# A macaron transformer layer on eight cores: first rows loaded ahead, casts re-spread, and most transposes made by transfers instead of TensorE

**Profiler page.** How to read it: one execution, slowest core, us unless ns; L and a number is a source line. 1 busy time by engine, 2 the same in 40 slices (tenths; PEclk the granted TensorE clock), 3 DMA queues, 4 the chain that set the end, 5 groups by cost and what they waited for, 6 DMA issues and landing times.

```text
span 1822.3 us, 31070 instructions; the slowest of 8 cores (1818.0 to 1822.3 us)
## 1 busy us (share of the span) xinstructions
PE 1783.2 (98%) x9872; PEld 866.1 (48%) x9872; DVE 776.2 (43%) x1697; ACT 504.7 (28%) x1110; POOL 187.1 (10%) x354
## 2 busy tenths in 40 slices
PE   4999999999999999999999999999999999999999
PEld 2444444444455445554454554455554444444444
DVE  4444115511677345656554423556443120441331
ACT  2221002202454246442332531244352131010110
POOL 2111101100011130104000000300000210000000
PEclk9999999999999999999999999999999999999999
DMA  8999986999999953446445644643454464554643
GB/s 201 240 197 192 191 197 147 204 192 190 212 184 190 185 169 124 143 130 166 139 140 141 191 144 142 170 139 128 134 180 148 143 177 156 169 156 152 197 158 107
DMA packets 111802, 303.64 MB, mean 167 GB/s; under 512 B 39200, under 2 KB 39328, under 8 KB 111648
## 3 DMA queue, kind: packets, MB, share of 16 engines
q1 hardware_dynamic: 99120, 256.50, 46.3%
q0 software_dynamic: 12240, 44.11, 18.7%
q10 hardware_dynamic: 288, 1.05, 0.2%
HBM read 311.12 MB, written 52.43 MB: 200 GB/s over the span
## 4 chain that ended last, share of the span: by engine, by line
PE 94%; DMA 2%; DVE 1%; issue 1%; ACT 1%; POOL 0%; DVEq 0%; ACTq 0%; SPq 0%; POOLq 0%
PE d_ps L838 35%; PE d_ps L878 31%; PE d_ps L855 18%; PE a_ps L950 2%; PE d_ps L950 2%; DMA ring<-gu_b 2%; PE a_ps L478 1%; PE a_ps L439 1%; PE a_ps L525 1%; DMA x_tm<-xin 1%; PE a_ps L440 1%; ACT ftm L457 0%; PE a_ps L332 0%; PE a_ps L490 0%; PE a_ps L551 0%
## 5 line engine op out<-in xcount | busy, mean ns | idle before, releaser
L878 PE MATMUL d_ps<-ring,big 128*128 128x512 bf16 x2176 | 487.3, 379 | 0.8 <-DVE th_t L1131 0.7
L878 PEld LDWEIGHTS d_ps<-ring,big 128*128 128x128 bf16 x2176 | 206.9, 98 | 233.5 <-issue 2.3
L1017 ACT ACTIVATE th_t<-d_ps 128x512 f32<-128x512 f32 x192 | 115.2, 600 | 597.3 <-PE d_ps L838 597.3
L838 PE MATMUL d_ps<-fmX,ring 128*128 128x512 bf16 x1152 | 265.1, 381 | 4.3 <-DMA ring<-gu_b 2.9
L838 PE MATMUL d_ps<-fmZ,ring 128*128 128x512 bf16 x1152 | 255.6, 379 | 0.0
L1131 DVE SCALAR_TENSOR_TENSOR th_t<-th_t,d_ps 128x512 f32<-128x512 f32 x192 | 131.7, 686 | 230.4 <-ACT th_t L1017 230.3
L457 ACT ACTIVATE ftm<-a_ps,nmax 128x128 bf16<-128x128 f32 x512 | 146.1, 369 | 236.5 <-DVE nmax L447 236.5
L838 PEld LDWEIGHTS d_ps<-fmZ,ring 128*128 128x128 bf16 x1152 | 110.8, 98 | 126.6
L838 PE MATMUL d_ps<-fmY,ring 128*128 128x512 bf16 x768 | 169.2, 379 | 1.4 <-ACT fmY L341 1.4
L838 PEld LDWEIGHTS d_ps<-fmX,ring 128*128 128x128 bf16 x1152 | 109.2, 98 | 126.0 <-issue 7.5
L855 PE MATMUL d_ps<-fmX,ring 128*128 128x512 bf16 x640 | 144.3, 379 | 0.0
(11 more groups left out here) (89 smaller groups left out, 1499.9 us busy)
## 6 DMA issues: line engine op xcount, KB each, us to landing
ring<-gu_b SPq DMA_DIRECT2D x144, 512.0 KB, 3.6
ring<-w_b SPq DMA_DIRECT2D x128, 512.0 KB, 3.6
ring<-d_b SPq DMA_DIRECT2D x72, 512.0 KB, 3.7
w_b<-w_f POOLq DMA_DIRECT2D x32, 512.0 KB, 11.0
ring<-gu_i POOLq DMA_DIRECT2D x24, 512.0 KB, 16.3
gu_b<-ring SPq DMA_DIRECT2D x24, 512.0 KB, 16.6
ring<-q_b SPq DMA_DIRECT2D x16, 512.0 KB, 6.2
ring<-k_b SPq DMA_DIRECT2D x16, 512.0 KB, 5.9
```

Of the source, the lines that this page charges most:

```text
L838: r = e.matmul(d_ps[bank][:, :], ring[:, so + g * 1024 + k * 128:so + g * 1024 + (k + 1) * 128], xT[:, k * 512:(k + 1) * 512], start=(k == ...
L878: r = e.matmul(d_ps[t][:, :], lhs[:, o:o + 128], ring[:, so + i * 512:so + (i + 1) * 512], start=(s == 0 and i == 0), stop=(s == n_slots - ...
L1017: e.activation(th_t[:, (n % 2) * 512:(n % 2 + 1) * 512], d_ps[2 * (n % 2)][:, :], AF.Tanh, scale=TANH_SC).then_inc(s_tanh, 1)
```

**Starting point.**

- median of 3 runs: 1826.13 us (1824.95 to 1828.0)
- profiled execution, its own time: 1823.83 us
- its span on the slowest core: 1822.3 us
- spans of the 8 cores: 1818.0 to 1822.3 us
- TensorE matmul busy: 1783.2 us (98%), 9872 instructions
- VectorE busy: 776.2 us (43%)
- ScalarE busy: 504.7 us (28%)
- GpSimd busy: 187.1 us (10%)
- DMA moved: 303.64 MB, mean 167 GB/s
- granted TensorE clock: 1.0 on every core
- chain that ended last: TensorE 94%, DMA 2%, VectorE 1%, ScalarE 1%

**Computes.**

```python
# batch x: (8, 2048, 1024); per batch element
x = x + 0.5 * ffn(layernorm(x))          # gate and up 1024 -> 3072, silu, down; int weights
x = x + attn_layer(layernorm(x))
x = x + 0.5 * ffn(layernorm(x))

def attn_layer(a):                        # 16 heads of 64, 128 random features
    qp, kp = phi(a @ Wq * s, omega), phi(a @ Wk * s, omega)
    # phi: exp(z - max(z)) / sqrt(128) + 1e-6, z = q @ omega.T - 0.5 |q|^2
    # causal linear attention: running sums S_kv += k v^T, s_k += k
    attn = concat_heads(qp @ S_kv / (qp @ s_k + 1e-6)) @ Wo
    h = gamma * norm(a + attn, eps=1e6) + beta          # the inner norm
    return relu(h @ W1 + b1) @ W2 + b2                   # 1024 -> 4096 -> 1024
```

**Modification.** The change has four parts. The first four row tiles are loaded in halves by SyncE and ScalarE, and the first weight loads, the later rows and the first stores wait for them; GpSimd takes the first four `rstd` between its first loads. The casting pieces are spread otherwise over the first 36 slots, the second pass and the attention of block 0. The transposes of the inner norm (all blocks), of the attention outputs (all blocks) and of the features (blocks 1 to 3) become DMA_TRANSPOSE transfers from SyncE; ScalarE then applies gamma and beta in place, and no longer copies features or outputs there. For blocks 1 to 3 scores and outputs stand one item later, and the windows of ticks over which the attention of the blocks is spread are 74, 68, 138 and 96 where they were 80, 72, 144 and 104.

```diff
+FX_BLOCK = 1
...
+        WINDOW = ((74, 84), (68, 136), (138, 184), (96, 268))
...
+                e.wait_ge(s_x[b * 4 + j], 32 if b == 0 else 16)
...
-        def pe_i_tick(e, b, k):
-            if k in (5, 6, 7, 8):
-                j = k - 5
-                e.wait_ge(s_ixf, 4 * b + j + 1)
-                for f in range(8):
-                    o = (f % 2) * 512 + j * 128
-                    r = e.transpose(a_bf[f // 2][:, o:o + 128],
-                                    itm_of(b)[:, 8192 + j * 1024 + f * 128:
-                                              8192 + j * 1024 + (f + 1) * 128], ident[:, :])
-                r.then_inc(s_itr, 1)
+        def sp_i_transpose(e, b, j):
+            e.wait_ge(s_ixf, 4 * b + j + 1)
+            if j == 0:
+                e.wait_ge(*((s_up, 96), (s_wo, 32), (s_wo, 48), (s_wo, 64))[b])
+            e.dma_start(c_buf[b][:, :].rearrange("p (k t) -> p k t", k=8)
+                        [:, :, j * 128:(j + 1) * 128],
+                        itm_of(b)[:, 8192 + j * 1024:8192 + (j + 1) * 1024],
+                        transpose=True).then_inc(s_ixb, 16)
         def act_i_tick(e, b, k):
             if k in (9, 10, 11, 12):
-                e.wait_ge(s_itr, 4 * (b + 1))
+                e.wait_ge(s_ixb, 64 * (b + 1))
                 for f in (2 * k - 18, 2 * k - 17):
                     e.activation(c_buf[b][:, f * 512:(f + 1) * 512],
-                                 a_bf[f // 2][:, (f % 2) * 512:(f % 2 + 1) * 512], AF.Identity,
+                                 c_buf[b][:, f * 512:(f + 1) * 512], AF.Identity,
                                  bias=gbc[:, 8 + f:9 + f],
                                  scale=gbc[:, f:f + 1]).then_inc(s_iev, 1)
...
+        FX = 32 * FX_BLOCK
+        def depth(b):
+            return 3 if b < FX_BLOCK else 4
...
             e.wait_ge(s_rm, t + 1)
             if t >= 3:
                 e.wait_ge(s_dlt, t - 2)
+            if t >= FX + 3:
+                e.wait_ge(s_fxb[(t - 3) % 4], 16 * ((t - 3 - FX) // 4 + 1))
...
+        def sp_ftr(e, t):
+            o = (t % 3) * 512
+            e.wait_ge(s_feat, t + 1)
+            e.wait_ge(s_o, t - 3)
+            e.dma_start(ffm[:, (t % 4) * 512:(t % 4 + 1) * 512]
+                        .rearrange("p (k t) -> p k t", k=4),
+                        ftm[:, o:o + 512], transpose=True).then_inc(s_fxb[t % 4], 16)
...
         def pe_scores(e, t):
             o = (t % 4) * 512
-            e.wait_ge(s_fme, t + 1)
+            if t < FX:
+                e.wait_ge(s_fme, t + 1)
+            else:
+                e.wait_ge(s_fxb[t % 4], 16 * ((t - FX) // 4 + 1))
...
-                e.wait_ge(s_otr, g - 1)
+                e.wait_ge(s_oxb[g % 2], 16 * (g // 2))
...
-        def pe_otr(e, g):
-            o = (g % 2) * 512
+        def sp_o_transpose(e, g):
+            b, c, k0 = g // 8, (g // 2) % 4, 4 * (g % 2)
             e.wait_ge(s_scl, 4 * g + 4)
-            e.wait_ge(s_fme, 32 * (g // 8) + min(4 * (g % 8) + 7, 32))
-            for j in range(4):
-                r = e.transpose(T_BF[:, 512 + j * 128:512 + (j + 1) * 128],
-                                aotm[:, o + j * 128:o + (j + 1) * 128], ident[:, :])
-            r.then_inc(s_otr, 1)
-        def act_oev(e, g):
-            b, c, k0 = g // 8, (g // 2) % 4, 4 * (g % 2)
-            e.wait_ge(s_otr, g + 1)
             if g % 8 == 0:
                 e.wait_ge(*((s_up, 72), (s_wo, 16), (s_v, 48), (s_v, 64))[b])
-            e.copy(o_buf[b][:, :].rearrange("p (k t) -> p k t", k=8)
-                   [:, k0:k0 + 4, c * 128:(c + 1) * 128],
-                   T_BF[:, 512:1024].rearrange("p (k t) -> p k t", k=4)).then_inc(s_oev, 1)
+            e.dma_start(o_buf[b][:, :].rearrange("p (k t) -> p k t", k=8)
+                        [:, k0:k0 + 4, c * 128:(c + 1) * 128],
+                        aotm[:, (g % 2) * 512:(g % 2 + 1) * 512],
+                        transpose=True).then_inc(s_oxb[g % 2], 16)
...
         def pe_attn(e, b, s):
-            i, t0 = s // 2, 32 * b
+            i, t0, back = s // 2, 32 * b, depth(b)
             if s % 2 == 0:
                 if i < 32:
                     pe_proj(e, t0 + i)
-                if 0 <= i - 3 < 32:
-                    pe_scores(e, t0 + i - 3)
+                if 0 <= i - back < 32:
+                    pe_scores(e, t0 + i - back)
             else:
-                if i >= 8 and i % 4 == 0:
-                    pe_otr(e, 8 * b + i // 4 - 2)
-                if 0 <= i - 1 < 32:
+                if 0 <= i - 1 < 32 and b < FX_BLOCK:
                     pe_ftr(e, t0 + i - 1)
                 n_delta = t0 + min(max(i - 1, 0), 32)
-                if 0 <= i - 4 < 32:
-                    pe_out(e, t0 + i - 4, n_delta)
+                if 0 <= i - back - 1 < 32:
+                    pe_out(e, t0 + i - back - 1, n_delta)
                 if 0 <= i - 1 < 32:
-                    if i - 4 < 0 and t0 > 0:
+                    if i - back - 1 < 0 and t0 > 0:
                         e.wait_ge(s_scl, t0)
-                    elif i - 4 > 0:
-                        e.wait_ge(s_scl, t0 + i - 4)
+                    elif i - back - 1 > 0:
+                        e.wait_ge(s_scl, t0 + i - back - 1)
                     pe_delta(e, t0 + i - 1)
...
         def act_attn(e, b, s):
...
                 if i < 32:
                     act_exp(e, t0 + i)
             else:
-                if 0 <= i - 2 < 32:
+                if 0 <= i - 2 < 32 and b < FX_BLOCK:
                     act_fme(e, t0 + i - 2)
-                if i >= 9 and (i - 1) % 4 == 0:
-                    act_oev(e, 8 * b + (i - 1) // 4 - 2)
...
-                if b == 0 and s % 4 == 1:
+                if b == 0 and s % 7 in (1, 4):
...
-            for t in (0, 2):
-                e.dma_start(xt(t), xin[t * 128:(t + 1) * 128, :]).then_inc(s_x[t], 16)
+            for t in range(4):
+                e.dma_start(xt(t)[:, 0:512],
+                            xin[t * 128:(t + 1) * 128, 0:512]).then_inc(s_x[t], 16)
             e.dma_start(ident[:, :], idb_in).then_inc(s_const, 16)
             e.dma_start(maskji[:, :], msk_in).then_inc(s_const, 16)
             e.dma_start(b1c[:, :], b1c_in).then_inc(s_const, 16)
             e.dma_start(gbc[:, :], gbc_in).then_inc(s_const, 16)
-            e.wait_ge(s_x[2], 16)
+            e.wait_ge(s_lc[0], 16)
...
+                if n == 0:
+                    e.wait_ge(s_lc[4], 16)
...
-            turn_at = {}
-            for which, b, at in ((LN2, 1, (105, 110, 114, 118)), (LN2, 2, (156, 160, 164, 168)),
-                                 (LN3, 0, (180, 181, 182, 183)), (LN2, 3, (217, 225, 232, 240)),
-                                 (LN3, 1, (264, 265, 266, 267)), (LN3, 2, (348, 349, 350, 351)),
-                                 (LN3, 3, (380, 382, 384, 386))):
+            ln_turn = {n: [] for n in range(len(slots))}
+            i_turn = {n: [] for n in range(len(slots))}
+            o_turn = {n: [] for n in range(len(slots))}
+            f_turn = {n: [] for n in range(len(slots))}
+            for which, b, at in ((LN3, 0, (180, 181, 182, 183)), (LN3, 1, (264, 265, 266, 267)),
+                                 (LN3, 2, (348, 349, 350, 351)), (LN3, 3, (380, 382, 384, 386))):
                 for j in range(4):
-                    turn_at[at[j]] = (which, b, j)
+                    ln_turn[at[j]].append((which, b, j))
+            for b, at in enumerate((137, 185, 269, 333)):
+                for j in range(4):
+                    i_turn[at + j // 2].append((b, j))
+            for b, (ticks, begin) in enumerate(WINDOW):
+                for g in range(8):
+                    at = 2 * (4 * g + depth(b) + 5)
+                    o_turn[begin + at * ticks // (2 * NSTEP) + 8].append(8 * b + g)
+                if b >= FX_BLOCK:
+                    for i in range(32):
+                        f_turn[begin + (2 * i + 2) * ticks // (2 * NSTEP) + 7].append(32 * b + i)
+                if b < 3:
+                    for j in range(4):
+                        ln_turn[begin + (LN_STEP[j] - 2) * ticks // (2 * NSTEP) + 8].append(
+                            (LN2, b + 1, j))
...
-                if n in turn_at:
-                    sp_ln_transpose(e, *turn_at[n])
+                for t in f_turn[n]:
+                    sp_ftr(e, t)
+                for which, b, j in ln_turn[n]:
+                    sp_ln_transpose(e, which, b, j)
+                for b, j in i_turn[n]:
+                    sp_i_transpose(e, b, j)
+                for g in o_turn[n]:
+                    sp_o_transpose(e, g)
...
+            e.wait_ge(s_x[1], 32)
             e.dma_start(slot(0), slots[0][0], max_dma_last_dim=8192).then_inc(s_lc[0], 16)
-            e.wait_ge(s_x[2], 16)
+            e.wait_ge(s_half, 1)
+            pool_ln_rstd(e, LN1, 0, 0)
+            pool_ln_rstd(e, LN1, 0, 1)
             e.dma_start(slot(1), slots[1][0], max_dma_last_dim=8192).then_inc(s_lc[1], 16)
-            e.wait_ge(s_x[3], 16)
```

(91 more changed lines are left out.)

20 lines of the change are left out of this document (7 added, 13 removed).

**Predicted.** The prediction took TensorE, busy 98% of the span, to bound the kernel. From 1826 us it took 35 for transposes and 7 for the front and added 4 of new waits: 1788 us, range 1777 to 1804.

**Effect.** The kernel now needs 0.95% less time.

The changed kernel takes 1805.6 us (median of 5 runs, 1803.38 to 1814.89) where the kernel before takes 1826.13 us. The ratio is 0.9905 with a 95% interval of 0.9893 to 0.9917: 1.0% faster. The forecast was 1788 us, so of the 38 us that it gave, 20.5 came.

A forecast was written before the change was run, and what follows sets the result against it.

The forecast's parts named there:

- the front gains 7 us: At the kernel's start: first large matmul near 20 to 22 instead of 29.58 us; 7 us gained after ring waits.
- 160 groups of four transposes at 0.22 us are 35 us: On TensorE's queue: 640 feature, output and inner-norm transposes removed, each group of four costing about 0.22 us, save 35 us.
- 4 us of new waits from the transfers; there is room on the DMA: SyncE's 144 added transfers: DMA share 0.66 in block 1's attention leaves room; block tails and tighter windows add 4 us.
- The way to the other side: Attention features: 96 late transfers each hold TensorE 0.5 us, 48 us, plus block tails: 1835 us; slower by over 0.2%: 0.07.

**Why the prediction was half right: the gain is behind the casts, and the DMA took the rest.**

The forecast was 1788 us (1777 to 1804), a gain of 38 us; the kernel took 1805.6 us, a gain of 20.5. The direction was right, the size was not.

**The main cause.** Up to about 640 us the DMA engines have next to no room: integer weights are loaded and cast, stored, and 48 further pieces of weights are cast. The DMA share is 0.94 over the first 640 us of the kernel before and 0.96 of the changed one. TensorE ran nearly without a wait there too, once it had started (606.8 us busy of 640); but what is taken off TensorE alone, it then waits for the DMA. The changed kernel starts its first large matmul 9 us earlier (20.0 instead of 29.0 us on the mean core) and still is 6.6 us ahead when block 0's attention begins (447.7 instead of 454.3). In that attention it lays eight new output transfers and three more cast pieces onto a full DMA, and reaches the first W1 matmul of block 0 at 670.6 us instead of 667.5, on the slowest core at 677.9 instead of 669.4. With 36 of the 48 cast pieces left out and the loads that would read them reading another, equally large weight, it reaches it at 651.6 us and the ratio to the kernel before falls from 0.9905 to 0.9758, about 1782 us on the scale of the 1826.13 us before: below the forecast.

Nearly all that is missing is missing ahead of W1. Behind it the forecast had 31.7 us of transposes less the 4 us of new waits, and 26.4 came. Ahead of it the forecast had 7 us of the front and 3.5 of 16 groups of transposes, together 10.5 earlier, and the slowest core arrived 8.5 later.

**Step "the front gains 7 us" (9 us less 2 of waits).** Wrong as a gain of the whole; this is the first failed step. The start itself was forecast well (20 to 22 us, measured 19.7). But with the new front alone on the kernel before, the time ratio was 0.9995 (0.9982 to 1.0007): nothing. The forecast had the DMA share of 1.03 from 30 to 100 us in hand and charged 2 us for it. In that kernel most was gone at the end of the first pass already, which was done at 200.8 us; the kernel before, in another group of runs, had it done at 202.1.

**A term that the sum lacks: the casts.** The change also takes five of eleven cast pieces out of the first pass, and spreads 23 instead of 20 over block 0's attention and just behind it. The forecast gave this neither a gain nor a cost. In the first pass it was a gain: with 6 pieces in it the pass was done at 196.7 us, with 11 at 200.8, measured together and with the same front. So 4 of the 6.7 us by which the changed kernel is ahead there (195.4 instead of 202.1) come with the casts and not with the front. In block 0's attention it was a cost, priced below together with the output transfers.

**Step "160 groups of four transposes at 0.22 us are 35 us".** Right where TensorE is the limit. From W1 of block 0 to the end lie 144 of the groups (96 of features, 24 of outputs, 24 of inner norms), 31.7 us by that price; the mean core took 26.4 us less there (1152.8 to 1126.4). The 5.3 us that are missing are nearly all in block 1, where the stage from W1 to the next gate and up part got 5.4 us shorter (196.2 to 190.8) instead of 10.6. TensorE waited there 3.4 us for the exponentials and 1.8 us for an output buffer, where it had waited 0.6 us for exponentials and 1.0 us for ScalarE's output copy before: the steps now come so close together that the chain of projection, row maximum and exponentials of one item does not always fit. With the features of blocks 1 to 3 back on TensorE and the same windows, these waits were 1.0 and 0.7 us. This is argued from the waits; no run widened that window. The other 16 groups lie in block 0, ahead of W1, and nothing of them is left at W1. As a price, the timeline of the pipelined queue was the right source: the Trainium skill (VectorE: DVE Perf Modes, "The three transpose paths") gives 390 ns for one 128x128 transpose on TensorE; an estimate by that figure is 250 us for 640 of them. Four in a row took 0.22 us here, so the measurement decides.

**Step "4 us of new waits from the transfers; there is room on the DMA".** Right in size for blocks 1 to 3 (5.3 us are missing there, see above, where 4 were counted), wrong for block 0, and this is the second failed step, the one that cost most. The room was read from 560 to 760 us, share 0.66, as that of block 1's attention. It is an average over two stages of the kernel before: 0.97 from 560 to 640 us, where the casts still run in block 0's attention, and 0.45 from 640 to 760. The times to landing were read the same way: 2.7 to 9.8 us, median 4.8, over the whole kernel before. The four transfers of block 0's attention are its slow end, 8.4 to 9.8 us on that core, and all others took at most 6.5. In block 0's attention the eight output transfers met a full DMA. On the slowest core one took 32.1 us to land, TensorE waited 12.5 us before block 0's output projection and 9.2 us for the buffer behind another, and on all eight cores it waited 4.2 to 16.9 us before the projection. In the last of these waits the two queues shared the engines evenly; this is the DMA view of the changed kernel from 610 to 635 us (packets, MB, share of 16 engines):

```profile
q0 software_dynamic: 459, 1.62, 55.0%
q1 hardware_dynamic: 1847, 3.04, 50.1%
```

The transfers stand in the second queue together with the weight loads, and GpSimd's queue, with the casts, takes as large a share of the engines' time. The Trainium skill (DMA: Bandwidth & Descriptors, "Queues, rings and completion order") says that each engine takes turns between its queues packet by packet. The near even split of the time would fit that; the packets that the profile counts, 459 and 1847, do not split evenly, so the trace does not show turns of one packet each.

**Is it the output transfers or the denser casts?** Both load the same resource, and undoing either one took back about the same. With block 0's outputs back on TensorE the ratio was 0.9871, and TensorE waited for the ring's weights, 18 us on the slowest core, about half of it in block 0's attention. With the casts spread as before it was 0.9878. In the group of these two runs the changed kernel's own program up to W1 was there too (in the kernel with the features of blocks 1 to 3 back on TensorE): it arrived at 684.8 us, the two others at 668.8 and 669.5. So either relief bought some 15 us there, but the two were never undone together, so they are not two gains of 15 us to be added; neither brought the early start back. Up to W1 these are one profiled execution each, and the changed kernel arrived at 670.6 in its own runs, so the size of this step is loose; what makes them differ was not tried. Taking cast work away gave more: without 16 pieces W1 started at 659.3 us in that group, without 36 pieces at 651.6 in another.

**Why the slowest core lost more than the mean.** With the DMA this full the cores came out unequal: in the changed kernel W1 started between 655.4 and 677.9 us on the eight cores, in the kernel before between 665.2 and 669.4. The quickest core waited only 4.2 us before the projection and 1.9 us for the buffer, where the slowest waited 12.5 and 9.2, and ended at 1782.2. The metric takes the slowest. Why a given core is served worse was not tried.

**The clock.** It is a small part. After the 7.3 us wait for that buffer the slowest core ran its next eight large matmuls in 3.36 us where eight take 1.89, so near the lower of the two clock levels (1.2 GHz); the stretch from 580 to 590 us was granted 0.66, the next 10 us 1.00, and from 620 to 640 us, with the 12.5 us wait in it, 0.74. The eight matmuls lost 1.5 us; over the kernel it is a few us, an estimate, and a consequence of the waits.

**The way to the other side** that the forecast named, 96 late feature transfers, did not happen: they land in 2.7 us at the median, 7.5 at most, and putting the features back on TensorE cost 15.7 us behind W1.

**What to carry to other kernels.**

Before counting what is saved on the busiest engine, look at the DMA share of the same stage in short stretches. An average over 200 us hid a stage at 0.97 behind one at 0.45. Where the share is near 1.0, as here up to 640 us, engine time that is saved can come back as waits even if the engine seems 98% busy, and work moved within such a stretch needs a term of its own in the sum. Transposes as transfers paid here where the share was 0.45 to 0.5 before, and cost where it was 0.95 and more; a deadline with little slack, such as the last transfer before a projection, showed it first. When a wait is removed, look whether one of another name has come: here for the weight loads.

**What the runs showed of the hardware that was not expected.**

A DMA_TRANSPOSE of half the size takes as long to issue as the full one: 1.20 us for 128x512 (median of 96), 1.22 us for 128x1024 before. On a full DMA an issue itself stalls: one took 11.4 us, and one of the layer norm's 17.9 us, and meanwhile SyncE issued no weight load. The feature transfers landed sooner (2.7 us at the median) than the full ones of before (4.8). The same program's arrival at a stage varied by 22.5 us over the eight cores of one execution when the DMA was full (655.4 to 677.9 us), with all granted clocks between 0.992 and 0.998. And its mean varied by 14 us between two groups of runs (670.6 and 684.8), in which the kernel before differed by 3 us in its whole time (1826.13 and 1829.39).
